# Tokens' transposition at full width, a second operand buffer in the tail, and the experts' biases as one fp32r product

## The chip, the cores and the metric

One core of a Trainium2 chip runs the whole kernel in one launch. The metric is the time of one execution on the device, in microseconds (us). Engines are called PE or TensorE (matmuls and transposes), DVE or VectorE, ACT or ScalarE, POOL or GpSimd, and SP (SyncE, which here only issues DMAs).

## What is computed

The input x is [32 images, 128 channels, 32x32 pixels] in float32. Two layers of two blocks each:

```
# layer 0
x = x + recurrence(layernorm over channels(x))     # batch norm, tanhshrink(W_in x), h = tanh(W_ih u + W_hh h + b), W_out h: 1024 steps, 32 images at once
t = tokens(x)
t = t + mixture(layernorm(t))                      # router softmax, best 2 of 8 experts, sum of p * (t @ expert_w + expert_b)
# layer 1
x = x + conv_rows(layernorm over channels(x))      # 32 rows in order, out = relu(conv9(row + previous out) + bias)
t = t + scan(layernorm(t))                         # Wx batch-normalised over all tokens, y = sigmoid(Wx + V y): 1024 steps
```

The experts' biases enter as gates (tokens x 8) times expert_b (8 x 128); the gates have two values per token that aren't zero.

## The kernel before, in words

The 1024 steps of the first recurrence are the backbone. A group is four steps (128 tokens: 4 pixels of 32 images); there are 256. `run(slot)` walks through 270 slots, one for each group, and in every slot each stage works on the group that is its `LAG` behind: `z` (input product) 0, `rnn` 1, `moe` 2, `put` 3, `conv` 11, `ln` 13, `wx` 14. So a slot in the middle holds four steps of the recurrence for one group, and router, experts, convolution and layernorm for older groups. The order of the work in a slot is written out by hand for each engine; a semaphore stands between any two engines that hand something over. Slots run in pairs (s = 0, then s = 1), in a hardware loop where the set of stages is the same (`segments`): 120 pairs in the middle of the kernel are one loop. A loop edge stands between s = 1 and the next s = 0.

PE order in a slot, with the step of the recurrence (`step(t)`, L855: 16 products with WHH, L863, then 8 with WIH for the next step, L851): step 0; first gap: tokens' transposition of the last block as a product with the identity in four quadrants (L886, waits for T3C), output product WOUT (L898), experts' biases as a product of the gates in four quadrants (L904, waits for GTX, adds to bT in PSUM); step 1; second gap: `wx` (L914) and `z` (L922); step 2; third gap: T1, the transposition of the tokens joined with the router (L931), and 14 or 13 taps of the convolution (L951); step 3; fourth gap: six products with the experts (L944) and three transpositions at full width (L976, L979, L980). Each step waits for `h_sb`, the transposed state H.

DVE order in a slot: H for step 0 (L642); statistics of the last layernorm (L651, L653); TC, the residual sum of the tokens (L660, waits for WOUT's `o_ps`, then for `xr_ld` and `moe_ps`, and its address is worked out from the loop's variable); experts 0 and 1 (L674, L672; they wait for ACC, which ACT copies from PSUM after the biases' product, L514); H; experts 2 to 5; LTOK (L686, waits for POOL's R3, L443); INP (L691); H; in one slot of each pair statistics of `wx` (L698); experts 6 and 7; the sum of the two accumulators (L703); two layernorms' statistics (L706 to L713), each answered by POOL (L451 to L458) and used in L716 and L720; the best two experts (L723 to L729); H; the gates (L733 to L746: GA, GB, their sum GP, GQ, GR); and GTX, the gates transposed (L749). ACT makes the tanh of each step (L507) behind whatever stands ahead of it, among this the exponential of the router (L531), which waits for L723.

POOL prepares the convolution's operands in the slots with s = 1: CI + Y (L430), CCH (L432, the high part), CCL (L434, the low part). There is one buffer of each. In slots with s = 0 it makes T3C = X + Y (L464), which needs Y, the convolution's result (ACT, L526).

After slot 258 no recurrence is left (`late`): slots 259 to 269, of which three pairs are a loop, hold the rest of the convolution, layernorm and `wx`, with `keep_warm` products (L797) between. DVE joins the batch norm's statistics in slot 267 (L647) and after the loop (L756). Then the second recurrence runs by itself (L1016).

Of the kernel before, what the change touches and what calls it, by code (L numbers as in the profile page):

```python
# [20 lines left out]
NE = 8  # L21
# [24 lines left out]

def metaformer(nc, x, w_inT, b_in, w_ihT, b_ih, w_hhT, b_hh, w_outT, b_out, gamma0, beta0,
# [8 lines left out]
    with ctx:  # L56
# [22 lines left out]
        EB4 = sb("EB4", [128, C])  # L79
# [30 lines left out]
        LTOK = sb("LTOK", [128, C])  # L110
        T3C = sb("T3C", [128, 2 * TOK])
        LC = sb("LC", [128, 2, TOK])
        MV5, MVD, MVQ = sb("MV5", [128, 2]), sb("MVD", [128, 1]), sb("MVQ", [128, 1])
        CCH, CCL = (sb(n, [128, 2 * IMGS, WW + 2 * PAD], F32R) for n in ("CCH", "CCL"))
# [3 lines left out]
        GTX = sb("GTX", [128, TOK])  # L118
# [42 lines left out]
        eb_zero, quad_ready = sem("eb_zero"), sem("quad_ready")  # L161
# [42 lines left out]
        late_weights = [(EB4[32 * q:32 * q + NE, :], expert_b) for q in range(4)]  # L204
# [11 lines left out]
        def run(body):  # L216
# [11 lines left out]
            return over  # L228

# [111 lines left out]
        def _(pool):  # L341
# [16 lines left out]
            nc.gpsimd.memset(CCH[:, :, :].bitcast(F32), 0.0)  # L358
            nc.gpsimd.memset(CCL[:, :, :].bitcast(F32), 0.0).then_inc(consts, 1)
# [7 lines left out]
                                    pattern=[[32, 4], [0, NE]], channel_multiplier=-1).then_inc(quad_ready, 1)  # L367

# [41 lines left out]
            nc.gpsimd.memset(Y[:, :, :], 0.0).then_inc(ys_zero, 1)  # L410

            pool.wait_ge(ys_zero, 1)

            def slot(i, s, on, nxt):
# [7 lines left out]
                if "conv" in on and first:  # L422
                    if "put" in on:
                        pool.wait_ge(xl_sb, n)
                    else:
# [3 lines left out]
                    ci = CI[:, :, :, :].rearrange("p a b w -> p (a b) w")[:, bass.ds((row & 1) * B + b0, 2 * IMGS), :]  # L429
                    nc.gpsimd.tensor_tensor(ci, ci, Y[:, bass.ds(b0, 2 * IMGS), :], ALU.add).then_inc(ci_sum, 1)  # L430
                    wait_first(pool, ci_sum, (q >> 1) + 1, pool_waits)
                    nc.gpsimd.tensor_copy(CCH[:, :, PAD:PAD + WW], ci).then_inc(cch_ready, 1)  # L432
                    wait_first(pool, cch_ready, (q >> 1) + 1, pool_waits)
                    nc.gpsimd.tensor_tensor(CCL[:, :, PAD:PAD + WW], ci, CCH[:, :, PAD:PAD + WW], ALU.subtract  # L434
                                            ).then_inc(cc_ready, 1)
# [3 lines left out]
                if "ln" in on:  # L439
# [3 lines left out]
                    nc.gpsimd.tensor_tensor(R3[:, :], V3[:, :], NHALF[:, 0:1], ALU.pow).then_inc(r3_ready, 1)  # L443
                if "moe" in on:
# [31 lines left out]
        def _(act):  # L476
# [24 lines left out]
            def slot(i, s, on, nxt):  # L501
# [9 lines left out]
                if "put" in on:  # L511
                    act.wait_ge(acc_ps, n + 1)
# [3 lines left out]
                if "z" in on:  # L516
                    act.wait_ge(z_ps, i + 1)
                    act.wait_ge(inp_ready, i)
                    for k in range(KI):
# [49 lines left out]
        def _(dve):  # L569
# [65 lines left out]
            def slot(i, s, on, nxt):  # L635
# [10 lines left out]
                if isinstance(i, int) and i == GROUPS + LAG["wx"] - 3:  # L646
                    nc.vector.bn_aggr(MV4[:, :], WXS[:, 0:GROUPS // 2 - 2, :].rearrange("p t s -> p (t s)"))  # L647
# [16 lines left out]
                def experts(es):  # L664

                    for e in es:
                        src = EPS_BANKS[e // 4][:, (e % 4) * C:(e % 4 + 1) * C]
                        acc = (ACC, ACC2)[e % 2]
                        if e >= 2:
                            dve.wait_ge(comb, NE * n + e - 1)  # L670
# [29 lines left out]
                if "put" in on:  # L700
                    experts(range(6, NE))
                    dve.wait_ge(comb, NE * n + NE)
# [28 lines left out]
                if "moe" in on:  # L731
# [10 lines left out]
                    nc.vector.tensor_tensor(GP[:, :], GA[:, :], GB[:, :], ALU.add).then_inc(g_ready, 1)  # L742
# [47 lines left out]
        def _(pe):  # L790
# [49 lines left out]
            def slot(i, s, on, nxt):  # L840
# [34 lines left out]
                if late and s == 1:  # L875
                    keep_warm(4)
# [202 lines left out]
```

## Time and profile before

| | us |
|---|---|
| median of 3 runs | 3831.07 (3830.43 to 3832.53) |
| profiled execution, own time | 3830.28 |
| its span | 3828.5 |
| PE busy | 3645.6 (95%) |
| DVE busy | 2462.5 (64%) |
| ACT busy | 1447.9 (38%) |
| POOL busy | 1357.7 (35%) |

Loading and normalising takes the first 140 us or so, the slots go to about 3196, the second recurrence takes the rest. A busy PE is not a PE at its peak: the ends of matmuls are modelled and they overlap, so the share of 95% doesn't say that PE sets the time.
### The profile page before, as it was taken

What the parts mean: (1) busy time and instruction counts of PE and PEld (TensorE: products, weight loads), DVE (VectorE), ACT (ScalarE), POOL (GpSimd) and SP (SyncE); (2) the same over time, 40 slices, a digit from 0 to 9 for tenths busy, and PEclk for the clock granted to TensorE, in tenths of its full rate; (3) what the DMA queues carried; (4) which work ended last, traced back from release to release, by engine and by line L of the source; (5) the groups of instructions that cost most, each with busy time, mean ns of one, the idle gap of its engine ahead of it and who ended that gap; (6) DMA issues with size and microseconds to landing.
All of it is one profiled execution on the core that took longest, in us unless ns stands there. A gap on an engine that the chain in (4) does not pass through costs nothing.

```text
span 3828.5 us, 228271 instructions
## 1 busy us (share of the span) xinstructions
PE 3645.6 (95%) x90768; PEld 3067.5 (80%) x90768; DVE 2462.5 (64%) x10716; ACT 1447.9 (38%) x5317; POOL 1357.7 (35%) x3151
## 2 busy tenths in 40 slices
PE   6799999999999999999999999999999988988987
PEld 5678989899898899888998889988899875444444
DVE  8777777777777777777777777777777762111111
ACT  8533333333333333333333333333333322333332
POOL 6434444444444444444444444444444441000000
PEclk8899999999999999999999999999999999999999
DMA  5100000000000000000000000000000000121112
GB/s 173 51 7 12 12 11 11 11 11 12 11 11 11 11 12 11 11 11 11 12 11 11 11 11 12 11 11 11 11 12 11 11 19 18 53 76 51 53 53 63
DMA packets 219010, 90.06 MB, mean 24 GB/s; under 512 B 139952, under 2 KB 205904, under 8 KB 218704
## 3 DMA queue, kind: packets, MB, share of 16 engines
q1 hardware_dynamic: 218832, 87.28, 8.8%
q8 instruction: 161, 2.64, 0.3%
q14 instruction: 17, 0.14, 0.0%
HBM read 53.70 MB, written 33.55 MB: 23 GB/s over the span
## 4 chain that ended last, share of the span: by engine, by line
PE 60%; DVE 18%; issue 11%; POOL 4%; ACT 3%; DVEq 3%; POOLq 0%; DMA 0%; ACTq 0%; SPq 0%
PE bank L863 16%; PE bank L851 7%; DVE ACC L674 6%; PE bank L898 6%; PE bank L951 6%; PE bank L1022 6%; PE bank L944 5%; PE bank L1006 5%; ACT Y L560 3%; POOL R L458 2%; PE bank L1030 2%; PE bank L922 1%; DVE H L642 1%; PE bank L886 1%; PE bank L931 1%
## 5 line engine op out<-in xcount | busy, mean ns | idle before, releaser
L863 PE MATMUL bank<-WHH,H 128*32 128x128 f32 x32768 | 1095.7, 274 | 33.6 <-DVE H L642 31.2
L863 PEld LDWEIGHTS bank<-WHH,H 128*32 128x32 f32 x32768 | 858.7, 110 | 133.4 <-DVE H L642 88.5
L851 PE MATMUL bank<-WIH,INP 128*32 128x128 f32 x16384 | 635.8, 273 | 1.5 <-DVE INP L691 1.5
L674 DVE SCALAR_TENSOR_TENSOR ACC<-bank,GR,ACC 128x128 f32<-128x128 f32 x1792 | 513.0, 333 | 0.8 <-ACT ACC L514 0.3
L851 PEld LDWEIGHTS bank<-WIH,INP 128*32 128x32 f32 x16384 | 469.0, 110 | 1.9 <-DVE INP L691 1.8
L1022 PEld LDWEIGHTS bank<-Y,VT 128*32 128x32 f32 x8192 | 162.7, 108 | 318.5 <-ACT Y L560 306.9
L531 ACT ACTIVATE EX<-MX 128x1 f32<-128x1 f32 x256 | 75.5, 295 | 815.7 <-DVE MX L723 815.7
L773 DVE TENSOR_SCALAR bank<-INP,SH 128x512 f32<-128x512 f32 x66 | 49.7, 754 | 505.6 <-ACT Y L560 505.6
L507 ACT ACTIVATE HTOK<-bank 128x128 f32<-128x128 f32 x1024 | 278.8, 272 | 244.9 <-PE bank L863 229.2
L560 ACT ACTIVATE Y<-bank 128x32 f32<-128x32 f32 x1024 | 202.0, 197 | 418.5 <-PE bank L1022 418.5
L1030 PE MATMUL bank<-INP 128*32 128x512 bf16 (+1 forms) x4096 | 351.1, 344 | 3.6 <-issue 3.6
L951 PE MATMUL bank<-CCH,CWL 128*128 128x256 f32 x1152 | 350.3, 304 | 2.2 <-DVE LTOK L686 2.2
L951 PE MATMUL bank<-CCH,CWH 128*128 128x256 f32 x1152 | 350.1, 304 | 1.5 <-DVE LTOK L686 1.5
L642 DVE STREAM_TRANSPOSE H<-HTOK 128x128 f32<-128x128 f32 x1024 | 313.6, 306 | 51.2 <-ACT HTOK L507 48.7
L951 PE MATMUL bank<-CCL,CWH 128*128 128x256 f32 x1152 | 339.6, 295 | 0.0
L1022 PE MATMUL bank<-Y,VT 128*32 128x32 f32 x8192 | 277.1, 207 | 59.0 <-issue 6.6
L451 POOL TENSOR_SCALAR V<-MV 128x1 f32<-128x1 f32 x256 | 56.7, 221 | 758.7 <-DVE MV L708 758.7
L496 ACT COPY bank<-BG 128x128 f32<-128x128 f32 x1026 | 276.1, 269 | 38.0 <-PE bank L831 5.8
L898 PE MATMUL bank<-H,WOUT 128*32 128x128 f32 x8192 | 270.5, 273 | 0.5 <-ACT LC L547 0.5
L1006 PE MATMUL bank<-XR,ACC 128*32 128x64 f32 x4032 | 266.0, 354 | 0.0
L660 DVE SCALAR_TENSOR_TENSOR TC<-bank,BOUT,XR 128x128 f32<-128x128 f32 x256 | 115.7, 452 | 196.7 <-PE bank L898 196.5
L441 POOL TENSOR_SCALAR V<-MV 128x1 f32<-128x1 f32 x256 | 57.0, 223 | 500.5 <-DVE MV L653 500.5
(157 smaller groups left out, 7361.9 us busy)
## 6 DMA issues: line engine op xcount, KB each, us to landing
CI<-in_x SPq DMA_DIRECT2D x64, 256.0 KB, 2.7
XR<-in_x SPq DMA_DIRECT2D x32, 512.0 KB, 4.7
lt_rows<-LC SPq DMA_DIRECT2D x256, 64.0 KB, 1.6
XR<-lt_rows SPq DMA_DIRECT2D x32, 512.0 KB, 3.6
out<-X SPq DMA_DIRECT2D x8, 2048.0 KB, 10.1
WHH<-in_w_hhT SPq DMA_DIRECT2D x1, 1024.0 KB
X<-in_conv_w SPq DMA_DIRECT2D x1, 576.0 KB
WIH<-in_w_ihT SPq DMA_DIRECT2D x1, 512.0 KB
```

The lines of the kernel that those rows point to most:

```text
L496: nc.scalar.copy(bPRE[t % 2][:, 0:128], BG[:, :]).then_inc(bias_ready, 1)
L507: nc.scalar.activation(HTOK[:, :], bPRE[t % 2][:, 0:128], ACT.Tanh).then_inc(tanh_done, 1)
L560: nc.scalar.activation(YS[:, w, :], bank[w // 16][:, (w % 16) * B:(w % 16 + 1) * B], ACT.Sigmoid).then_inc(y2, 1)
L642: nc.vector.transpose(H[:, 1 - s, :, t, :], HTOK[:, :].rearrange("p (k i) -> p k i", k=KH)).then_inc(h_sb, 1)
L674: ins = nc.vector.scalar_tensor_tensor(acc[:, :], src, GR[:, e:e + 1], acc[:, :], ALU.mult, ALU.add)
L851: mm(pre[B * j:B * j + B, 0:128].rearrange("p (k i) -> p k i", k=KH), INP[:, par, k, t * B:(t + 1) * B], of_group(WIH[:, k, :], j), start= ...
L863: last = mm(bPRE[t % 2][B * j:B * j + B, 0:128].rearrange("p (k i) -> p k i", k=KH), H[:, ph, k, pt, :], of_group(WHH[:, k, :], j), start= ...
L898: last = mm(bM[m, 0:TOK], WOUT[:, k, m], H[:, s, k, :, :].rearrange("p s b -> p (s b)"), start=(k == 0), stop=(k == KH - 1), skip_group_ch ...
L951: last = mm(bC[:, 0:2 * TOK].rearrange("p (b w) -> p b w", w=WW), w4[:, at * C:(at + 1) * C], tok[:, :, at:at + WW], start=(k == 0), stop= ...
L1006: last = mm(bank[h][m, at:at + PIECE * B].rearrange("p (w b) -> p w b", b=B), FWST[:, m], src, start=False, stop=True, skip_group_check=True)
L1022: last = mm(bank[w // 16][m, (w % 16) * B:(w % 16 + 1) * B], VT[:, m], YS[:, (w - 1) % WW, :], start=False, stop=True, skip_group_check=True)
L1030: mm(bank[6][m, 0:WARM if piece is None else WARM_PIECE], ZERO[:, m], ZERO[:, 0:WARM if piece is None else WARM_PIECE], start=True, stop=True)
```

## The change

- Tokens' transposition: L886's four quadrants become one transposition at full width, moved from the first gap of its slot to the end of the slot before.
- Experts' biases: L904 goes. The gates are written as 24 columns, spread over four quadrants of partitions: high part, low part, high part (G3, rounded to fp32r); expert_b is loaded three times into each quadrant (12 DMAs instead of 4) and POOL turns it once into high and low rows (EBX). ACT copies the transposed gates to fp32r (GTXR). One fp32r product in the third gap, ahead of T1, writes bM[128:256], and DVE adds it to ACC2 with an instruction of its own ahead of experts 6 and 7.
- ACT's copy of ACC no longer waits for the biases.
- Tail: CCH and CCL get a second half; from slot 259 on POOL makes the next pair's operands a pair ahead; pairs from 128 on aren't a loop any more; the statistics are joined in slot 259 instead of 267; other counts of `keep_warm`.

```diff
@@ segments
-        if out and kind[p] == kind[out[-1][0]]:
+        if out and p < GROUPS // 2 and kind[p] == kind[out[-1][0]]:
@@ loads and constants
-        late_weights = [(EB4[32 * q:32 * q + NE, :], expert_b) for q in range(4)]
+        late_weights = [(EB4[32 * q + NE * c:32 * q + NE * c + NE, :], expert_b) for q in range(4) for c in range(3)]
+        COMBS = NE + 1
+        LATE = GROUPS + LAG["put"]
+        LATE_L, LATE_PAIR, EARLY = LATE - LAG["ln"], (LATE - LAG["conv"]) // 2, (LATE - LAG["wx"]) // 2
@@ POOL, once
+            link(nc.gpsimd.tensor_copy(EBX[:, :], EB4[:, :]))
+            link(nc.gpsimd.tensor_tensor(EB4[:, :], EB4[:, :], EBX[:, :], ALU.subtract))
+            link(nc.gpsimd.tensor_scalar(EB4[:, :], EB4[:, :], ROWL, None, ALU.mult))
+            link(nc.gpsimd.tensor_scalar(EBX[:, :], EBX[:, :], ROWH, None, ALU.mult))
+            nc.gpsimd.tensor_tensor(EBX[:, :], EBX[:, :], EB4[:, :], ALU.add).then_inc(ebx_ready, 1)
@@ POOL, new function
+            def operands(j, b0, row, half):
+                ci = CI[:, :, :, :].rearrange("p a b w -> p (a b) w")[:, bass.ds((row & 1) * B + b0, 2 * IMGS), :]
+                nc.gpsimd.tensor_tensor(ci, ci, Y[:, bass.ds(b0, 2 * IMGS), :], ALU.add).then_inc(ci_sum, 1)
+                wait_first(pool, ci_sum, j + 1, pool_waits)
+                nc.gpsimd.tensor_copy(CCH[:, half, :, PAD:PAD + WW], ci).then_inc(cch_ready, 1)
+                wait_first(pool, cch_ready, j + 1, pool_waits)
+                nc.gpsimd.tensor_tensor(CCL[:, half, :, PAD:PAD + WW], ci, CCH[:, half, :, PAD:PAD + WW], ALU.subtract
+                                        ).then_inc(cc_ready, 1)
@@ POOL, slot
-                if "conv" in on and first:
+                if "conv" in on and first and not (is_late(i) and q >> 1 > LATE_PAIR):
...
+                    operands(q >> 1, b0, row, 0)
...
+                if is_late(i) and "conv" in on and first and q + 2 < GROUPS:
+                    j = (q >> 1) + 1
+                    pool.wait_ge(conv_ps, j - 1)
+                    operands(j, (j % (PER_ROW // 2)) * 2 * IMGS, j // (PER_ROW // 2), (j - LATE_PAIR) % 2)
@@ ACT, slot, between steps 0 and 1
-                    act.wait_ge(acc_ps, n + 1)
+                    act.wait_ge(gt_sb, n + 1)
+                    act.wait_ge(acc_ps, n)
+                    nc.scalar.copy(GTXR[:, :], GTX).then_inc(gtr_ready, 1)
+                    act.wait_ge(t1_ps, n + 1)
                     act.wait_ge(t23_ps, n)
                     nc.scalar.copy(ACC[:, :], bT[:, 0:C]).then_inc(acc_sb, 1)
@@ DVE, slot
-                if isinstance(i, int) and i == GROUPS + LAG["wx"] - 3:
-                    nc.vector.bn_aggr(MV4[:, :], WXS[:, 0:GROUPS // 2 - 2, :].rearrange("p t s -> p (t s)"))
+                if is_late(i) and i == LATE:
+                    nc.vector.bn_aggr(MV4[:, :], WXS[:, 0:EARLY, :].rearrange("p t s -> p (t s)"))
...
                 if "put" in on:
+                    dve.wait_ge(acc_ps, n + 1)
+                    dve.wait_ge(comb, COMBS * n + 6)
+                    nc.vector.tensor_tensor(ACC2[:, :], ACC2[:, :], bM[:, TOK:2 * TOK], ALU.add).then_inc(comb, 1)
                     experts(range(6, NE))
...
-                    nc.vector.tensor_tensor(GP[:, :], GA[:, :], GB[:, :], ALU.add).then_inc(g_ready, 1)
+                    nc.vector.tensor_tensor(GP[:, :], GA[:, :], GB[:, :], ALU.add)
+                    nc.vector.tensor_tensor(G3.rearrange("p (c e) -> p c e", e=NE)[:, 0:3:2, :],
+                                            GA[:, None, :].to_broadcast([128, 2, NE]),
+                                            GB[:, None, :].to_broadcast([128, 2, NE]), ALU.add).then_inc(g_ready, 1)
                     dve.wait_ge(g_ready, o + 1)
-                    nc.vector.tensor_tensor(GQ[:, :, 0:NE], QUAD[:, :, :], GP[:, None, :].to_broadcast([128, 4, NE]),
-                                            ALU.mult).then_inc(gq_ready, 1)
+                    nc.vector.tensor_tensor(G3[:, NE:2 * NE], GP[:, :], G3[:, 0:NE], ALU.subtract).then_inc(g3_ready, 1)
                     nc.vector.tensor_scalar(GR[:, :], GP[:, :], R1[:, 0:1], None, ALU.mult).then_inc(gr_ready, 1)
+                    dve.wait_ge(g3_ready, o + 1)
+                    nc.vector.tensor_tensor(GQ[:, :, 0:3 * NE], QUAD[:, :, 0:1].to_broadcast([128, 4, 3 * NE]),
+                                            G3[:, None, :].to_broadcast([128, 4, 3 * NE]), ALU.mult).then_inc(gq_ready, 1)
                     dve.wait_ge(gq_ready, o + 1)
-                    dve.wait_ge(acc_ps, o)
-                    nc.vector.transpose(GTX[:, :], GQ[:, :, :].rearrange("p q e -> p (q e)")).then_inc(gt_sb, 1)
+                    dve.wait_ge(gtr_ready, o)
+                    dve.wait_ge(inp_ready, i + 1 if "z" in on else GROUPS)
+                    nc.vector.transpose(GTX, GQ[:, :, :].rearrange("p q e -> p (q e)")).then_inc(gt_sb, 1)
@@ PE, slot, first gap
-                if "ln" in on:
-                    pe.wait_ge(t3c_ready, (l >> 1) + 1)
...
-                    for m in groups:
-                        last = mm(tok[m, :], T3C[:, half + m.start:half + m.stop], IDN, start=late,
-                                  stop=True, skip_group_check=True)
-                    last.then_inc(t4_ps, 1)
...
-                if "put" in on:
-                    pe.wait_ge(gt_sb, n + 1)
-                    for m in groups:
-                        last = mm(bT[m, 0:C], GTX[:, m], EB4[:, :], start=False, stop=True, skip_group_check=True)
-                    last.then_inc(acc_ps, 1)
@@ PE, slot, third gap, ahead of T1
+                if "put" in on:
+                    pe.wait_ge(gtr_ready, n + 1)
...
+                    mm(bM[:, TOK:2 * TOK], GTXR[:, :], EBX[:, :], start=True, stop=True, skip_group_check=True
+                       ).then_inc(acc_ps, 1)
@@ PE, slot, end
+                if "ln" in nxt:
+                    if late and s == 0:
+                        keep_warm(4)
+                    pe.wait_ge(t3c_ready, ((l + 1) >> 1) + 1)
...
+                    part = TOK * ((1 - s + LAG["ln"]) % 2)
+                    mm(tokens_at(1 - s, nxt), T3C[:, part:part + TOK], IDN, start=("put" not in nxt), stop=True,
+                       is_transpose=True, skip_group_check=True).then_inc(t4_ps, 1)
```

## Rows read from the trace of the kernel before

**Rows 1.** Waits, 400 to 3000 us: who waited for whom, us, times, longest.
```profile
DVE TC L660 <- PE bank L898: 172.1, 222, 0.9
...
PEld bank L863 <- DVE H L642: 64.1, 223, 0.4
```

**Rows 2.** Timeline of PE, one pair of slots: start, us, what, count, idle before.
```profile
2004.13 1.08 PE L863 MATMUL bank<-WHH,H 128*32 128x128 f32 x32
...
2015.44 0.27 PE L979 MATMUL bank<-IDRW,ACC 128*128 128x128 f32 x1
2015.54 0.27 PE L980 MATMUL bank<-IDRW,ACC 128*128 128x128 f32 x1
2015.97 1.08 PE L863 MATMUL bank<-WHH,H 128*32 128x128 f32 x32 [0.16 <-DVE H L642]
...
2017.31 0.40 PE L886 MATMUL bank<-IDRW,T3C 128*32 128x128 f32 x8
2017.53 1.06 PE L898 MATMUL bank<-H,WOUT 128*32 128x128 f32 x32
2018.40 0.40 PE L904 MATMUL bank<-EB,GTX 128*32 128x128 f32 x8
```

**Rows 3.** Timeline of PE, start of the pair after it.
```profile
2027.48 0.75 PE L863 MATMUL bank<-WHH,H 128*32 128x128 f32 x20
```

**Rows 4.** Timeline of DVE, the same pair.
```profile
2004.55 0.29 DVE L739 TENSOR_SCALAR GB<-IOTA,IXF,G 128x8 f32<-128x8 f32 x1
...
2007.44 0.45 DVE L660 SCALAR_TENSOR_TENSOR TC<-bank,BOUT,XR 128x128 f32<-128x128 f32 x1 [0.88 <-PE bank L898]
...
2008.56 1.08 DVE L674 SCALAR_TENSOR_TENSOR ACC<-bank,GR,ACC 128x128 f32<-128x128 f32 x4
...
2015.61 0.31 DVE L642 STREAM_TRANSPOSE H<-HTOK 128x128 f32<-128x128 f32 x1
...
2017.17 0.30 DVE L749 STREAM_TRANSPOSE GTX<-GQ 128x128 f32<-128x128 f32 x1
2017.80 0.31 DVE L642 STREAM_TRANSPOSE H<-HTOK 128x128 f32<-128x128 f32 x1 [0.33 <-ACT HTOK L507]
...
2018.44 0.18 DVE L653 BATCH_NORM_AGGREGATE MV<-ST 128x2 f32<-128x6 f32 x1 [0.15 <-DVE ST L651]
2019.30 0.45 DVE L660 SCALAR_TENSOR_TENSOR TC<-bank,BOUT,XR 128x128 f32<-128x128 f32 x1 [0.67 <-PE bank L898]
```

**Rows 5.** Chain of waits behind TC: start, us, what.
```profile
2006.81 0.10 DVEq L656
```

**Rows 6.** Sequencer's instructions at the loop edge: op, ns, first and last start.
```profile
L226 DVEq ALU_OP  x1: 40/40/40, 2017.3 to 2017.3; - x1
...
L226 DVEq FUSED_REGOPS  x1: 85/85/85, 2017.7 to 2017.7; - x1
```

**Rows 7.** Sequencer's instruction behind GB (L739).
```profile
L741 DVEq ALU_OP  x1: 40/40/40, 2004.6 to 2004.6; - x1
```

**Rows 8.** Groups of DVE instructions, 400 to 3000 us: busy us, mean ns.
```profile
L703 DVE TENSOR_TENSOR ACC<-ACC 128x128 f32<-128x128 f32 x223 | 65.1, 292 | 7.7
...
L744 DVE TENSOR_TENSOR GQ<-QUAD,GP 128x32 f32<-128x32 f32 x223 | 43.0, 193 | 7.6
```

**Rows 9.** Timeline of POOL, R3.
```profile
2008.97 0.57 POOL L443 TENSOR_TENSOR R<-V,NHALF 128x1 f32<-128x1 f32 x1
```

**Rows 10.** Timeline of ACT, tail: first of four results Y.
```profile
3151.70 0.47 ACT L526 ACTIVATE Y<-bank,CB 128x256 f32 x1 [2.66 <-PE bank L951]
```

**Rows 11.** Timeline of ACT, tail: last of the four.
```profile
3186.51 0.47 ACT L526 ACTIVATE Y<-bank,CB 128x256 f32<-128x256 f32 x1 [2.59 <-PE bank L951]
```

**Rows 12.** Chain of waits, tail.
```profile
3154.64 0.72 POOL CI L430
...
3157.17 1.78 PE bank L951 x14
```

**Rows 13.** Chain of waits, end of the tail.
```profile
3186.32 3.47 DVE MV L647
```

More of the change, by code:

```diff
@@ L78, in metaformer @@
         VT = sb("VT", [128, C])
-        EB4 = sb("EB4", [128, C])
+        EBX = sb("EBX", [128, C], F32R)
         RB = sb("RB", [128, NE])
@@ L110, in metaformer @@
         LTOK = sb("LTOK", [128, C])
+        EB4 = LTOK
         T3C = sb("T3C", [128, 2 * TOK])
         LC = sb("LC", [128, 2, TOK])
+        ROW4 = LC[:, 0, 0:4 * NE].rearrange("p (q e) -> p q e", q=4)
+        ROW2, ROWL, ROWH = LC[:, 1, 0:2], LC[:, 1, 2:3], LC[:, 1, 3:4]
         MV5, MVD, MVQ = sb("MV5", [128, 2]), sb("MVD", [128, 1]), sb("MVQ", [128, 1])
-        CCH, CCL = (sb(n, [128, 2 * IMGS, WW + 2 * PAD], F32R) for n in ("CCH", "CCL"))
+        CCH, CCL = (sb(n, [128, 2, 2 * IMGS, WW + 2 * PAD], F32R) for n in ("CCH", "CCL"))
         GP = sb("GP", [128, NE])
@@ L117, in metaformer @@
         GQ = sb("GQ", [128, 4, 32])
-        GTX = sb("GTX", [128, TOK])
+        G3 = STX[:, 0, :, :].rearrange("p j s -> p (j s)").bitcast(F32R)
+        GTX, GTXR = TH[:, 0, :], sb("GTXR", [128, TOK], F32R)
         GR = sb("GR", [128, NE])
@@ L873, in slot @@
                 step(0)
-                late = "ln" in on and "put" not in on
-                if late and s == 1:
-                    keep_warm(4)
-                if "ln" in on:
-                    pe.wait_ge(t3c_ready, (l >> 1) + 1)
-                    if late:
-                        pe.wait_ge(comb_done, GROUPS)
-                    else:
-                        pe.wait_ge(y_ready, q >> 1)
-                    tok = tokens_at(s, on)
-                    half = TOK * ((s + LAG["ln"]) % 2)
-                    for m in groups:
-                        last = mm(tok[m, :], T3C[:, half + m.start:half + m.stop], IDN, start=late,
-                                  stop=True, skip_group_check=True)
-                    last.then_inc(t4_ps, 1)
+                late = is_late(i)
                 if "moe" in on:
@@ L927, in slot @@
                     pe.wait_ge(tc_ready, o + 1)
+                if "put" in on:
+                    pe.wait_ge(gtr_ready, n + 1)
+                    if isinstance(n, int) and n == 0:
+                        pe.wait_ge(ebx_ready, 1)
+                    mm(bM[:, TOK:2 * TOK], GTXR[:, :], EBX[:, :], start=True, stop=True, skip_group_check=True
+                       ).then_inc(acc_ps, 1)
+                if "moe" in on:
                     if "put" in on:
@@ L934, in slot @@
                 second, split = (s + LAG["conv"]) % 2, 14
+                half = ((q >> 1) - LATE_PAIR) % 2 if late else 0
+                if late and q == 2 * LATE_PAIR:
+                    keep_warm(8)
                 if "conv" in on and not second:
@@ L951, in taps @@
                         last = mm(bC[:, 0:2 * TOK].rearrange("p (b w) -> p b w", w=WW), w4[:, at * C:(at + 1) * C],
-                                  tok[:, :, at:at + WW], start=(k == 0), stop=(k == 3 * TAPS - 1))
+                                  tok[:, half, :, at:at + WW], start=(k == 0), stop=(k == 3 * TAPS - 1))
                     return last
@@ L955, in slot @@
                     pe.wait_ge(l_tok, l + 1)
-                if late and s == 1:
-                    keep_warm(4)
+                if late and "conv" not in on:
+                    keep_warm(6)
                 if "conv" in on and second:
@@ L964, in slot @@
                 step(3)
+                if "put" in on:
+                    pe.wait_ge(comb_done, n + 1)
                 if "moe" in on:
-                    if "put" in on:
-                        pe.wait_ge(comb_done, n + 1)
                     pe.wait_ge(tcl_ready, o + 1)
```

40 lines of the change are left out of this document (25 added, 15 removed).

## The prediction

> **What bounds the kernel now.** I read the waits of the middle of the kernel first, then the timelines of PE and DVE over one pair of slots, then the chain of waits. The busy share says PE. The waits say more: in all 223 slots between 400 and 3000 us the first weight load of the recurrence waited for H, DVE's transposition, 0.29 us each time (64.1 / 223) [rows 1]. The pair shows it. Step 0 of the slot with s = 1 starts at 2004.13, the next step 0 at 2015.97, the one after it at 2027.48 [rows 2, 3]: a long slot of 11.84 us and a short one of 11.51. The last H of the long slot starts on DVE at 2015.61 and PE 0.36 later [rows 2, 4], while PE's last product had started at 2015.54; products of that kind stand 0.10 apart. At the end of the short slot the margin is small, since L980 ends about there too. So the way round a slot is: step 0 on PE, the products up to the end of WOUT (L898), then TC on DVE, then DVE in order down to the last H, 2007.44 to 2015.61 = 8.17 us [rows 4], then 0.36 us to step 0. 3.31 + 8.17 + 0.36 = 11.84. What PE does after WOUT isn't on it.
>
> Two pieces of it are the sequencer's. Behind WOUT's end DVE's sequencer starts at 2006.81 on TC's counts and address, and TC runs at 2007.44 [rows 4, 5]: 0.63 us. At the loop edge, between GTX and the first H of the short slot, its work starts at 2017.3, when GR has ended, and H runs at 2017.80 [rows 4, 6]: 0.5 us.
>
> There are 242 full slots (14 to 255), 121 pairs. I work out a pair and multiply.
>
> **Transposition out of the first gap.** L886 starts at 2017.31 and WOUT at 2017.53 [rows 2]: WOUT ends 0.22 us earlier. TC can follow by as much, if nothing else holds it. The new transposition costs PE about 0.10 in the fourth gap (spacing of L979 and L980), beside DVE's gate chain: nothing on the path.
>
> **Biases out of the first gap.** L904 starts at 2018.40, so step 1 could start 0.22 earlier besides, but it stands behind WOUT, and TC doesn't wait for it. Worth 0 on the path. The one fp32r product costs PE about as much as one transposition, in the third gap, in which PE has room once the first gap is 0.44 shorter. No row shows such a product of 128 columns. At worst it takes what L904 took, 0.22, and PE would still have 2 x 0.22 - 0.22 - 0.10 = 0.12 less per slot than before; so it costs nothing there either.
>
> **The new addition on DVE.** It stands ahead of experts 6 and 7, in the middle of the 8.17 us, and nothing hides it: DVE is in order, and the sum of the accumulators, both layernorms and the router stand behind it. By the nearest rows: four of the experts' instructions, which read PSUM, take 1.08 us and start (1.08 - 0.33) / 3 = 0.25 apart [rows 4]; L703 takes 0.292, all in SBUF [rows 8]. I take 0.26; below it can't be under 0.2 (L703 less the same overlap), above 0.34 if nothing overlaps. Its wait for the product is over before: the product starts some 1.4 us behind step 2, and DVE comes to the addition after the H that follows.
>
> **The longer gates.** Between GP and GTX stood one dependent instruction, GQ, of 32 columns, 0.193 us [rows 8]. Now there are G3, its difference, and GQ of 96 columns. G3 overlaps GP (+0.08), the difference is one more dependent small instruction (+0.20), GQ grows by 64 columns at (292 - 193) / 96 = 1.03 ns each (+0.07): GTX starts 0.35 later. Bounds 0.25 and 0.45. What is late next differs between the slots:
> - Long slot: the first H moves from 0.27 behind the old GTX by 0.35, and the statistics behind it too. TC's sequencer work then starts about 0.03 after WOUT's earlier end. TC gains 0.22 - 0.03 = 0.19.
> - Short slot: the sequencer comes to the loop edge when GTX has been released (2017.17 + 0.35 = 2017.52, before 2017.3), so H moves from 2017.80 to about 2018.05, and L653 from 2018.44 to 2018.69 [rows 4, 6]. TC's 0.63 us can't start before about 2018.73; before, WOUT's end let them start at 2018.67. TC comes 0.05 later than 2019.30 instead of 0.22 earlier.
>
> One more clip: POOL's R3 ends at 2008.97 + 0.57 = 2009.54 [rows 9] and LTOK starts where experts 2 to 5 let it, 2008.56 + 1.08 less the overlap, which is the same moment. POOL's chain there starts from ACT's copies behind L980, which come about 0.17 earlier. I let 0.15 of the long slot's 0.19 stand.
>
> Long slot: -0.15 + 0.26 = +0.11. Short: +0.05 + 0.26 = +0.31. The pair +0.42, times 121 = +51 us.
>
> **A rule weighed.** At GB the sequencer's next instruction, L741, which needs nothing, starts at 2004.6 [rows 7], not before GB itself at 2004.55 [rows 4]: the sequencer stood still while GB waited for its semaphore. The Trainium skill (Perfetto Trace Analysis, DVE / Act Engine Instruction) says that the sequencer is ready for the next instruction once it has pushed one into the hardware wait queue, with its semaphores still open. By that rule the loop edge's work would not wait for GTX; what it would make of the sum is a rival below. The row speaks against it.
>
> **Start and slots 3 to 13.** Eight more small DMAs and six small POOL instructions lie at the start, POOL's five on EBX between normalising and a gather that PE doesn't need before the second slot: 0 to 1 us. In the slots without `ln` nothing is taken out before WOUT, and the addition comes in: 0 to 3 us. I put +1 for both.
>
> **The tail.** Four results Y start from 3151.70 to 3186.51 [rows 10, 11]: 34.8 us for three pairs, 11.6 each. In it POOL's CI + Y starts at 3154.64 and the convolution at 3157.17 [rows 12], so 2.5 us go by on operands that could have been made before; and the loop's addresses go with the loop. The new pair: Y, T3C and one transposition, about 2; `wx` 0.4; 14 taps 1.78 [rows 12]; LTOK's transposition, the next one, ACT's LC and `wx`, about 1.3; 13 taps about 1.8: 7.3. Three pairs save 3 x 4.3 = 13. The 3.47 us of L647 [rows 13] leave the last chain, partly hidden: 2 more. Together 15; the bounds are 8 (POOL's own work sets a pair at some 9.5) and 19.
>
> **Sum.** +51 + 1 - 15 = +37 on the profiled execution's own 3830.3 (span 3828.5): 3867. That execution lies 0.8 under the median of the runs, 3831.1, so the predicted median is 3868. I don't correct further.
>
> **Rivals.**
> - PE sets the slot after all. For: 95% busy, and at the end of the short slot L980 is as late as the last H. Then every slot gets 0.44 less and 0.22 more, 242 x -0.22 = -53, and 15 from the tail: 3763. It decides if DVE has at least 0.5 us of air per slot that I don't see. Against: the weight load's wait in all 223 slots. A half of it would be 3800. Together 0.13.
> - DVE's growth is mostly covered: the addition costs its low bound of 0.2 and WOUT's 0.22 arrives in both slots whole. The pair is then +-0.05, 121 pairs at most 6, less 15: 3822 to 3838, say 3830. For: bounds allow it. Against: the loop edge. Chance 0.14.
> - The sequencer runs ahead of waiting instructions. Then the short slot's H waits only for GR, 0.08 later, and TC gains 0.15 there too: the pair is 2 x 0.11 = +0.22, +27 + 1 - 15: 3844. Chance 0.11. That is the result of the rule of the Trainium skill named above.
> - The tail's second buffer doesn't do what it says, because POOL or the clock of a thinner PE sets the pair: +51 + 1 - 0: 3883. Chance 0.07.
> - My forecast, 3868: 0.55.
>
> A measurement of this kernel tells 0.2% (7.7 us) from no change. Faster holds the first rival and a share of the second (0.13 + 0.03 = 0.16), no change the rest of the second and a little of the third (0.13), slower the rest, 0.71. The likeliest case has its own range of 3846 (pair +0.25, tail -15) to 3890 (pair +0.55, tail -8). The range that should hold 8 in 10 reaches down to the second rival: 3829 to 3888.
>
> **What would show it.** In the profile after: the short slot's first H about 0.25 later against step 0 and TC no earlier; the long slot's TC 0.15 to 0.2 earlier; an addition of 0.3 us ahead of experts 6 and 7; slots of about 11.95 and 11.8; the weight load of step 0 waiting for H in every slot, longer than before; Y of the tail about 7.5 apart. I am wrong if step 0 comes right behind the last transposition without a wait (then PE sets the time), if the slots stay at 11.84 and 11.51, or if TC moves by the full 0.22 in both.

## The result, and the profile after

The changed kernel takes 3858.34 us (median of four runs, 3854.49 to 3858.96), the kernel before 3831.32 (3830.43 to 3832.53): ratio 1.0068, interval 1.0051 to 1.0086. It is slower by 27 us. The forecast was 3868, +37. The profiled execution of after is also its fastest, 3854.49 (span 3852.7); against the 3830.28 of before it is +24.2, and the accounting below is made between these two. In the rows of after, GTX has the name of the buffer that it now shares, TH, and G3 that of STX.

The page of after: the span, the busy times, the bytes of instructions, and the group of step 0's weight loads.
```profile
span 3852.7 us, 222410 instructions
PE 3659.0 (95%) x87186; PEld 2995.8 (78%) x87186; DVE 2579.3 (67%) x11484; ACT 1508.7 (39%) x5573; POOL 1359.0 (35%) x3162
...
q8 instruction: 160, 2.62, 0.3%
...
L913 PEld LDWEIGHTS bank<-WHH,H 128*32 128x32 f32 x32768 | 842.9, 109 | 238.3 <-DVE H L681 203.4
```

Two of the waits of after, 400 to 3000 us, which answer to [rows 1]: us in total, times, longest.
```profile
PEld bank L913 <- DVE H L681: 165.6, 550, 0.5
...
DVE TC L699 <- issue: 113.1, 219, 0.5
```

The weight loads of the recurrence wait more than twice as often and as long for H as before. Taken apart by step, the trace has 220 of these waits at step 0 (73.6 us), 110 at step 1 (31.6) and 219 at step 2 (60.2); before, all 223 were at step 0 (64.1). At step 0 alone it is 0.33 us a slot against 0.29. TC's wait is now put down to its own engine's issue in every slot, where it had been WOUT's bank. That means two things: in the short slot DVE's sequencer comes later than WOUT's result; in the long slot TC still moves with WOUT (below, with short gates, the first H there is 0.31 earlier and TC stays at 3.10).

The mean of 0.29 hid something in the kernel before. Its weight loads over one pair of slots, those that waited for H: the first stands behind a long slot, the second behind a short one.
```profile
2015.97 0.81 PEld L863 LDWEIGHTS bank<-WHH,H 128*32 128x32 f32 x32 [0.40 <-DVE H L642]
...
2027.48 0.81 PEld L863 LDWEIGHTS bank<-WHH,H 128*32 128x32 f32 x32 [0.17 <-DVE H L642]
```
As medians it is 0.40 behind the long slots and 0.17 behind the short ones (after: 0.50 and 0.17). And 0.17 is what the row also shows where PE's own work sets the slot, as the experiment with the statistics does in both slots; its waits, 400 to 3000 us:
```profile
PEld bank L879 <- DVE H L656: 37.5, 227, 0.2
```
So a wait for H in all 223 slots was no sign that DVE sets the short slot.

DVE's timeline of after over one pair of slots, the short one from step 0 at 2040.81, the long one from 2052.54; it answers to [rows 4].
```profile
2042.06 0.25 DVE L794 TENSOR_TENSOR GQ<-QUAD,STX 128x96 f32<-128x96 f32 x1
2042.34 0.31 DVE L799 STREAM_TRANSPOSE TH<-GQ 128x128 f32<-128x128 f32 x1
2042.85 0.31 DVE L681 STREAM_TRANSPOSE H<-HTOK 128x128 f32<-128x128 f32 x1 [0.19 <-issue]
...
2044.17 0.45 DVE L699 SCALAR_TENSOR_TENSOR TC<-bank,BOUT,XR 128x128 f32<-128x128 f32 x1 [0.49 <-issue]
...
2047.34 0.26 DVE L744 TENSOR_TENSOR ACC<-ACC,bank 128x128 f32<-128x128 f32 x1
2047.52 0.60 DVE L715 SCALAR_TENSOR_TENSOR ACC<-bank,GR,ACC 128x128 f32<-128x128 f32 x2
...
2052.18 0.31 DVE L681 STREAM_TRANSPOSE H<-HTOK 128x128 f32<-128x128 f32 x1
...
2054.08 0.31 DVE L799 STREAM_TRANSPOSE TH<-GQ 128x128 f32<-128x128 f32 x1
2054.31 0.27 DVE L681 STREAM_TRANSPOSE H<-HTOK 128x128 f32<-128x128 f32 x1
...
2055.64 0.45 DVE L699 SCALAR_TENSOR_TENSOR TC<-bank,BOUT,XR 128x128 f32<-128x128 f32 x1 [0.54 <-issue]
...
2057.87 0.41 DVE L727 TENSOR_SCALAR LTOK<-bank,MV,R 128x128 f32<-128x128 f32 x1
```

POOL's R3 of the long slot; it answers to [rows 9].
```profile
2057.27 0.57 POOL L473 TENSOR_TENSOR R<-V,NHALF 128x1 f32<-128x1 f32 x1
```

PE's timeline of after, the same short slot; it answers to [rows 2].
```profile
2040.81 1.08 PE L913 MATMUL bank<-WHH,H 128*32 128x128 f32 x32 [0.27 <-DVE H L681]
...
2046.86 0.33 PE L963 MATMUL bank<-EBX,GTXR 128*128 128x128 f32 x1
2047.02 0.45 PE L969 MATMUL bank<-IDRW,TC 128*128 128x136 f32 x2
...
2052.23 0.27 PE L1021 MATMUL bank<-IDRW,ACC 128*128 128x128 f32 x1
2052.34 0.27 PE L1029 MATMUL bank<-IDRW,T3C 128*128 128x128 f32 x1
2052.54 1.08 PE L913 MATMUL bank<-WHH,H 128*32 128x128 f32 x32
```

GTX (TH) starts 1.53 behind step 0 where it ran 1.20 behind it. The first H of the short slot is 2.04 behind step 0 (before 1.83), TC 3.36 (before 3.33); in the long slot TC is 3.10 (before 3.31). The addition runs 0.26 and pushes the next expert by 0.18. At the end of the short slot step 0 comes 0.36 behind H and 0.20 behind the new transposition: both ways arrive together there, since 0.20 behind the last product is where step 0 stands when PE alone holds it, and 0.37 behind H where H alone does. They did so before, too, in a row that I had not weighed enough. PE's timeline of the kernel before, the start of the last product of its short slot, which [rows 3] follows:
```profile
2027.28 0.27 PE L980 MATMUL bank<-IDRW,ACC 128*128 128x128 f32 x1
```
From there it was also 0.20 to step 0. As medians of all slots it is 0.21 in the short slot and 0.44 in the long one, before; 0.21 and 0.53 after.

The slots, as medians over some 110 pairs of each timeline (us behind step 0; later numbers of slots are such medians). The last six kernels are those of the experiments below:
```
                short: H1    TC   step2 step3  H4    slot | long: H1   TC   step2 step3  H4    slot | pair
before                 1.82 3.32  4.61  8.13 11.14 11.506 |      1.46 3.32  4.61  8.24 11.49 11.855 | 23.36
after                  2.04 3.36  4.61  8.27 11.38 11.749 |      1.77 3.10  4.34  8.11 11.56 11.925 | 23.67
transposition alone    1.82 3.14  4.39  7.94 10.96 11.419 |      1.46 3.10  4.39  8.03 11.38 11.747 | 23.17
no addition            2.05 3.37  4.62  8.28 11.17 11.757 |      1.56 3.10  4.34  8.11 11.34 11.708 | 23.47
short gates            1.82 3.14  4.39  8.05 11.16 11.528 |      1.46 3.10  4.34  8.11 11.56 11.925 | 23.45
no product             2.05 3.37  4.62  8.16 11.17 11.647 |      1.66 3.10  4.34  8.00 11.35 11.713 | 23.36
two additions          2.05 3.37  4.61  8.27 11.71 12.076 |      1.78 3.10  4.34  8.12 11.76 12.126 | 24.20
statistics later       1.72 3.10  4.39  7.91 10.92 11.393 |      1.46 3.10  4.39  8.03 11.05 11.513 | 22.91
```
H1, H4: start of the slot's first and last H. A slot in which H sets the end is H4 + 0.37; where it is longer than that, PE's work sets it.

Where the 24.2 us come from: the first H starts 1.3 us earlier; up to slot 13 3.2 us are lost; the 121 pairs after it lose 37.6 (0.31 each); from the last H (3163.95, before 3124.51) to the first result of the second recurrence it is 67.5 us, before 82.1, so the tail gives 14.6; the second recurrence is 0.7 shorter. -1.3 + 3.2 + 37.6 - 14.6 - 0.7 = 24.2.

The tail's part on ACT's timeline of after, which answers to [rows 10, 11]: two results that stand together.
```profile
3192.56 0.48 ACT L565 ACTIVATE Y<-bank,CB 128x256 f32<-128x256 f32 x1 [2.48 <-PE bank L992]
3199.76 0.47 ACT L565 ACTIVATE Y<-bank,CB 128x256 f32<-128x256 f32 x1 [2.48 <-PE bank L992]
```

And the chain of waits between them, which answers to [rows 12].
```profile
3193.24 0.73 POOL T3C L498
...
3194.02 0.33 PE bank L1029
3194.34 0.36 PE bank L945 x8
3194.70 1.99 PE bank L992 x14
3196.68 0.30 PE bank L1017
3197.01 0.27 ACT LC L586
...
3197.42 0.43 PE bank L945 x8
3197.85 1.89 PE bank L992 x13
```
No CI + Y stands between T3C and the convolution: 7.20 us from one Y to the next, 7.3 forecast.

### The profile page after: what moved, and what is told of

Its sections match the earlier page's. It is cut to its first block and busy times, and to the rows that moved or that the text cites. A ratio compares the mean times of both kernels' runs of the same rounds, so it can differ in the third digit from the quotient of the medians.

```text
span 3852.7 us, 222410 instructions
## 1 busy us (share of the span) xinstructions
PE 3659.0 (95%) x87186; PEld 2995.8 (78%) x87186; DVE 2579.3 (67%) x11484; ACT 1508.7 (39%) x5573; POOL 1359.0 (35%) x3162
## 3 DMA queue, kind: packets, MB, share of 16 engines
q8 instruction: 160, 2.62, 0.3%
## 5 line engine op out<-in xcount | busy, mean ns | idle before, releaser
L913 PEld LDWEIGHTS bank<-WHH,H 128*32 128x32 f32 x32768 | 842.9, 109 | 238.3 <-DVE H L681 203.4
L985 PE MATMUL bank<-EWH,TCH 128*128 128x512 f32 x512 | 229.3, 448 | 0.0
```

Of the source, the lines that this page charges most:

```text
L913: last = mm(bPRE[t % 2][B * j:B * j + B, 0:128].rearrange("p (k i) -> p k i", k=KH), H[:, ph, k, pt, :], of_group(WHH[:, k, :], j), start= ...
```

## The experiments

Theory V: the way over DVE sets both slots, as forecast. Its first rival P: PE's work sets the slot. The ratios are to the kernel before, which took 3830.8 us beside the first four experiments and 3831.0 beside the other four; steps between experiments are differences of medians. Each edit is shown by its main lines; "..." stands for what is left out.

**The transposition alone**, moved from the first gap to the slot's end in the kernel before.
```diff
-                    for m in groups:   # first gap, four quadrants
-                        last = mm(tok[m, :], T3C[:, half + m.start:half + m.stop], IDN, start=late,
...
+                if "ln" in nxt:        # end of the slot
...
+                    mm(tokens_at(1 - s, nxt), T3C[:, part:part + TOK], IDN, start=("put" not in nxt), stop=True,
+                       is_transpose=True, skip_group_check=True).then_inc(t4_ps, 1)
```

> Kernel before with one part of the change: the tokens' transposition at full width, at the end of the slot before; biases and tail as before. Theory V (a slot is as long as the way step 0, WOUT, TC, then VectorE in order to the last H; TensorE's own stream is a second way that is nearly as long in the short slot): TC comes 0.2 earlier in the long slot, of which R3 lets about 0.12 through, and 0.15 earlier in the short one, where TensorE's 0.10 for the new transposition clips it to 0.09; the pair 23.36 - 0.21 = 23.15, times 121 = -25: about 3806. Theory P (TensorE's stream alone sets the time): 0.22 - 0.10 less in every slot, 242 times = -29: about 3802. The two differ in the trace: V has the long slot at 11.73 with step 0 waiting for H, P has both slots shorter by 0.12 and no wait. Rival (the start of the transposition waits for T3C at the end of the short slot): slots not shorter, 3831.

Measured: 3808.0 us (3801.0 to 3810.8), ratio 0.994 (0.9923 to 0.9956). TC came 0.18 earlier in the short slot and 0.22 in the long one: without the gates' growth the loop edge takes only 0.04 of it. H4 of the short slot came 0.18 earlier, the slot only by 0.09: step 0 then stands 0.20 behind the moved transposition and 0.46 behind H. PE's way had gained 0.22 at step 2 and lost about 0.1 at the slot's end. So the move is worth 23 us, and it puts the short slot under PE's bound. The time alone doesn't tell V (3806) from P (3802). The long slot does: it fell by the 0.11 that H4 fell, with step 0 still 0.37 behind H and 0.44 behind the last product.

**After without the addition** (the product stays).
```diff
-                    nc.vector.tensor_tensor(ACC2[:, :], ACC2[:, :], bM[:, TOK:2 * TOK], ALU.add).then_inc(comb, 1)
```

> Kernel after, with VectorE's addition of the biases' product left out (the experts' biases are missing in the output); the product itself, the longer gates and all else stay. The addition takes 0.18 to 0.21 of VectorE's time in each slot after. Theory V1 (VectorE alone sets both slots): -0.21 in 242 slots = -51: about 3807, slots 11.72 and 11.54. Theory V2 (in the short slot TensorE's stream from step 2 on is just as long, with the product and the transposition added to the third and fourth gap): only the long slot gets shorter, pair -0.21, times 121 = -25: about 3833, slots 11.72 and 11.75. Theory P (TensorE alone): no change, 3858.

Measured: 3828.36, ratio 0.9994 (0.9984 to 1.0004). The long slot fell by 0.217, the short one not at all. PE's end of the short slot and the start of the next one, in this kernel:
```profile
2033.07 0.27 PE L1026 MATMUL bank<-IDRW,T3C 128*128 128x128 f32 x1
2033.28 1.08 PE L910 MATMUL bank<-WHH,H 128*32 128x128 f32 x32
```
And DVE's last H before it.
```profile
2032.70 0.31 DVE L681 STREAM_TRANSPOSE H<-HTOK 128x128 f32<-128x128 f32 x1
```
Step 0 could have come 0.37 behind H, at 2033.07, and came 0.21 later; it followed the transposition by the 0.21 that it also has in after. So V with H alone (3807) and P alone (3858) both fail, and the forecast with two ways (3833) is 5 us off. There are two ways through the short slot, of one length in after: one over DVE's second half, one over PE's third and fourth gap.

**After with gates of 8 columns**, no G3, no difference (the low parts of gates and biases are left out of the product).
```diff
-                    nc.vector.tensor_tensor(G3[:, NE:2 * NE], GP[:, :], G3[:, 0:NE], ALU.subtract).then_inc(g3_ready, 1)
...
-                    nc.vector.tensor_tensor(GQ[:, :, 0:3 * NE], QUAD[:, :, 0:1].to_broadcast([128, 4, 3 * NE]),
...
+                    nc.vector.tensor_tensor(GQ[:, :, 0:NE], QUAD[:, :, :], GP[:, None, :].to_broadcast([128, 4, NE]),
```

> Kernel after, with the gates as before (GP and GQ of 8 columns; G3 and its difference left out, so the low part of the gates is missing in the biases' term); product, addition and tail stay. GTX comes 0.35 earlier. Theory V: in the long slot nothing changes (TC there waits for WOUT), 11.93; in the short slot the first H comes about 0.24 earlier, TC about 0.15, the third H and with it step 2 too, so both ways get shorter by 0.15 to 0.18: 11.58; times 121 = -18 to -22: about 3838. Rival (the loop edge's sequencer work hides the longer gates, or TC has another gate): no change, 3858. Rival (the gates cost in both slots): -0.3 per pair or more, 3820.

Measured: 3830.89, ratio 0.9996 (0.9987 to 1.0006). The short slot fell by 0.221, its first H went back to 1.82 and its TC to 3.14; the long slot stayed at 11.925, though its first H came 0.31 earlier. So the gates' length costs 0.22 in the slot behind the loop edge, on PE's way as on DVE's, and nothing in the other. That the edge is the reason is argued from this difference of the slots; the last experiment shows a part of it. The gain is 27 us where theory V had 20.

**After with the biases as before**: the transposition and the tail alone. The edit is that of the last experiment, the addition goes as in the second one, GTX gets its own buffer again and ACT no longer copies it, and
```diff
-                    mm(bM[:, TOK:2 * TOK], GTXR[:, :], EBX[:, :], start=True, stop=True, skip_group_check=True
-                       ).then_inc(acc_ps, 1)
+                    for m in groups:   # first gap, behind WOUT
+                        last = mm(bT[m, 0:C], GTX[:, m], EB4[:, :], start=False, stop=True, skip_group_check=True)
```

> Kernel after with the biases undone: four-quadrant product in the first gap, four loads, gates of 8 columns and no addition, as before the change; transposition at full width and the tail's second operand buffer stay. Theory V: slots as in the run with the transposition alone (23.15 a pair, -25) and the tail as in the kernel after (-15): about 3791, faster than both kernels, and the biases' part then cost 3858 - 3791 = 67. Theory P: the biases' part took 0.22 off TensorE's first gap and put 0.27 into the others, so undoing it gives 242 x 0.05 = 12: about 3846. Rival (the tail's gain hangs on the biases' part): 3806.

Measured: 3794.98 (3793.0 to 3796.2), ratio 0.9904 (0.9888 to 0.9921). With the first experiment this splits the change by medians: transposition 3808.0 - 3830.8 = -23, tail 3795.0 - 3808.0 = -13, biases 3858.3 - 3795.0 = +63. The slots say the same of the biases: the pair is 23.16 here, 0.51 under after, times 121 = 62. P had 3846 for this kernel, V 3791.

**After without addition and product** (the biases are left out). The addition goes as in the second experiment, and
```diff
-                    mm(bM[:, TOK:2 * TOK], GTXR[:, :], EBX[:, :], start=True, stop=True, skip_group_check=True
-                       ).then_inc(acc_ps, 1)
```

> Kernel after, with VectorE's addition and TensorE's fp32r product both left out (the experts' biases are missing in the output); longer gates, ACT's copy GTXR, transposition and tail stay. It tells whether TensorE's stream was what held the short slot when the addition alone was left out (11.76, last H to step 0 0.585). Theory V2 (two ways, the longer one sets a slot): the short slot falls by the product's 0.17 to 11.58 and VectorE's way (11.54) is just below it; the long slot stays at 11.71, set by VectorE; the pair 23.465 - 0.17 = 23.29, times 121 = -21: about 3807. Rival (the short slot is held by something else, POOL or ACT): no change, 3828.

Measured: 3820.75, ratio 0.9973 (0.9962 to 0.9985); expected 3807, a miss in size. The short slot fell by 0.11 and the long one by nothing, step 3 of the short slot from 8.28 to 8.16. So the product costs PE's way 0.11, less than its spacing of 0.16 to T1 and far from nothing; and the rest of PE's growth over the transposition alone, 11.647 - 11.419 = 0.23, is the late first H, which passes through TC and the second H to step 2 (4.62 against 4.39). I had put that on DVE's way alone. Not all of the miss is the product's: the 121 pairs of the profiled execution save 12.7 us against the kernel without the addition, but its first H comes 3.2 later and it loses 4.0 behind the last H, where the granted clock is 0.83 from 3100 to 3150 us (0.92 without the addition alone).

**After with a second addition** of the same operands (the biases enter twice).
```diff
+                    dve.wait_ge(comb, COMBS * n + 7)
+                    nc.vector.tensor_tensor(ACC2[:, :], ACC2[:, :], bM[:, TOK:2 * TOK], ALU.add).then_inc(comb, 1)
```

> Kernel after, with the addition made twice, one behind the other (the biases enter the output twice). The second depends on the first and so costs its whole length, about 0.26 + 0.04 = 0.30. Theory V (VectorE's way has no air in either slot): both slots 0.30 longer, 12.23 and 12.05, 242 x 0.30 = +73: about 3931. Rival (air in the short slot behind TensorE): +0.30 in the long slot alone, +36: 3894. Theory P: no change.

Measured: 3936.98, ratio 1.0274 (1.0256 to 1.0291). The short slot grew by 0.33, the long one by 0.20. The second addition waits for the first and starts 0.30 behind it. From the third H to the last one both slots grew by 0.33: work on DVE ahead of experts 6 and 7 reaches the last H whole. In the long slot the third H comes 0.13 earlier than in after, because POOL's R3 ends 0.32 earlier against step 0 (4.98, after 5.29) and no longer holds LTOK. The 242 full slots so give 64 us where 242 x 0.30 = 73 had been expected; that the time came near the expected 3931 is luck, since the start gave the rest. Up to slot 13 this kernel lost 13 us more than after, and there the granted clock differs. Windows of it: stretch, its length, busy PE, PEld, DVE, ACT, POOL, granted clock, DMA's share, GB/s.
```profile
150.00:200.00 50.00, 44.76 (x1193) 38.13 (x1189) 28.57 (x125) 16.66 (x61) 8.37 (x22) 0.93 0.01 3
200.00:250.00 50.00, 41.66 (x909) 35.65 (x901) 31.22 (x144) 14.62 (x54) 9.89 (x26) 0.86 0.00 0
```
The same of after.
```profile
150.00:200.00 50.00, 43.64 (x1201) 36.79 (x1193) 32.01 (x145) 18.23 (x68) 10.31 (x27) 1.00 0.01 3
200.00:250.00 50.00, 43.08 (x1139) 35.68 (x1135) 37.14 (x166) 18.57 (x68) 11.36 (x30) 1.00 0.07 11
```
Six slots in a row (4 to 9 of the recurrence) took 13.0 to 13.5 us there where after's take 11.0 to 11.5: 12 us, of which the second addition's own part is at most 0.33 a slot. In one of them step 0's 32 products took 1.93 us, behind 1.49 idle; after has the same idle time, 1.49, ahead of that step and then takes 1.08. Why the clock fell in the one and not in the other stays open.

**Statistics of `wx` in DVE's wait**, on the fourth experiment's kernel: moved from ahead of experts 6 and 7, where only the long slot has them, to DVE's wait for R2.
```diff
-                if "wx" in on and s != LAG["wx"] % 2:        # ahead of experts 6 and 7
-                    dve.wait_ge(wx_ps, w + 1)
-                    nc.vector.bn_stats(WXS[:, bass.ds((w >> 1) & (GROUPS // 2 - 1), 1), :].rearrange("p t s -> p (t s)"),
...
+                    (the same lines)
                 if "put" in on:
                     dve.wait_ge(r2_ready, n + 1)
```

> The kernel with transposition and tail and with the biases as before (3795), and VectorE's statistics of wx (once a pair, 0.39 us, 0.31 of the way) moved from ahead of experts 6 and 7 to where VectorE waits for POOL's R2, 0.58 us. Theory V2: VectorE's way in the long slot gets 0.31 shorter and TensorE's stream, which ends at 11.50, takes over: long slot 11.50 to 11.55, short slot 11.42 as it was; pair -0.2 to -0.24, times 121 = -24 to -29: about 3768, the fastest of all. Rival (the statistics are late for wx in the next slot, or hold up XLT): no gain or a loss, 3795 or more.

Measured: 3762.29 (3759.4 to 3763.9), ratio 0.9818 (0.9801 to 0.9834): the fastest of all, 69 us under before, 96 under after and 33 under the fourth experiment, for which 24 to 29 had been expected. DVE's timeline of it shows the instruction in time that the engine had idle:
```profile
2026.99 0.43 DVE L728 BATCH_NORM_STATS2 WXS<-bank 128x256 f32 x1 [0.16 <-issue]
...
2029.40 0.31 DVE L656 STREAM_TRANSPOSE H<-HTOK 128x128 f32<-128x128 f32 x1
```
PE's timeline of it, the end of that slot, which is the long one.
```profile
2029.67 0.27 PE L994 MATMUL bank<-IDRW,T3C 128*128 128x128 f32 x1
2029.87 1.08 PE L879 MATMUL bank<-WHH,H 128*32 128x128 f32 x32
```
Step 0 stands 0.20 behind the transposition and 0.47 behind H, and so in both slots: here PE sets both, at 11.39 and 11.51. In the long slot H4 came 0.33 earlier and the slot only 0.23.

**Half the loop edges**: after, with two pairs of slots in a turn of the loop.
```diff
-                        with eng.Fori(p0, p0 + n) as p:
-                            pair(p, 2 * p0)
+                        with eng.Fori(0, n // c) as k:
+                            for u in range(c):
+                                pair(k * c + (p0 + u), 2 * p0)
```

> Kernel after, with two pairs of slots in one turn of the loop in the middle (60 turns instead of 120), so that every other short slot has no loop edge before it; nothing else changes. Theory V: without the edge the first H starts at 1.77 instead of 2.04 as in the long slot, TC about 0.17 earlier, and both ways with it: every other short slot 11.58 instead of 11.75, 60 x 0.17 = -10: about 3848. Rival (what makes H late in the short slot is not the edge's sequencer work): no change, 3858. Rival (the larger loop body costs time to fetch at each turn): slower than 3858.

Measured: 4062.67, ratio 1.0599 (1.0581 to 1.0616), a plain miss (3848 expected; slower than 3858 had been a rival). The page of it, the row of the instructions' queue (packets, MB, share):
```profile
q8 instruction: 813, 13.32, 1.4%
```
And its waits, 1000 to 3000 us.
```profile
PEld bank L915 <- issue: 105.3, 42, 4.2
PE bank L915 <- issue: 95.7, 40, 4.0
```
The bytes of instructions go from 2.62 to 13.32 MB, and PE then stands idle for up to 4.2 us with nothing to wait for that the profile shows, 42 times in 2000 us; in after no wait for issue in that stretch is longer than 0.54. A turn of two pairs takes 50.9 us on average where two pairs of after take 47.3; sixty turns make up all of the loss. Bytes and waits together point to the loading of instructions, the rival that had been named; no run here varies that alone.

What the edge itself costs can still be read, in the short slots that have none before them and no such wait. DVE's timeline of one, whose step 0 starts at 1538.09:
```profile
1539.87 0.27 DVE L683 STREAM_TRANSPOSE H<-HTOK 128x128 f32<-128x128 f32 x1
1540.06 0.26 DVE L692 BATCH_NORM_STATS2 ST<-bank 128x6 f32<-128x128 f32 x1
1540.83 0.18 DVE L694 BATCH_NORM_AGGREGATE MV<-ST 128x2 f32<-128x6 f32 x1 [0.51 <-DVE ST L692]
1541.50 0.44 DVE L701 SCALAR_TENSOR_TENSOR TC<-bank,BOUT,XR 128x128 f32<-128x128 f32 x1 [0.49 <-issue]
```
The first H stands at 1.77 (median of 53) as in the long slot, where after has 2.04 behind an edge: the edge holds H, as expected. But TC stands at 3.41 and the slot is 11.79, not the expected 11.58, since MV starts 0.77 behind ST where after has 0.41 in both slots. Nothing in the rows accounts for these 0.36. So halving the edges saved nothing even there, and what TC would gain without an edge and without this gap isn't shown.

## Why the prediction was right, point by point

- **What bounds the kernel.** Right for the long slot: DVE's growth made step 0's weight load wait longer, and taking the addition away gave 0.22 back (second experiment). The sentence "What PE does after WOUT isn't on it" failed for the short slot. Its margin, which I called small, was nothing: both ways were equally long. The 223 waits of 0.29 were a mean of 0.40 and 0.17, and 0.17 is also shown where PE sets the slot. The sign that I had named for being wrong, step 0 right behind the last transposition without a wait, was badly chosen for the same reason: in the short slot it does come 0.21 behind, with a wait listed.
- **Transposition out of the first gap.** Right in size: TC -0.22 in the long slot (forecast -0.19), and 0.11 at the slot's end. "Nothing on the path" failed for the short slot, where these 0.11 lie on PE's way.
- **Biases, "it costs nothing there either".** Failed for the short slot. The spacing of 0.16 lies under my 0.22, but the 0.12 that PE "would still have" less counted PE's work and not PE's way: the first gap's 0.44 lies ahead of step 2, which waits for the second H, and that for TC. Behind step 2 PE has the product and the transposition more: step 3 +0.14, the end +0.24. On DVE's way TC gives 0.04 and the addition 0.21: +0.24 as well, so the short slot's sum came out by luck, though I had followed one way only.
- **The addition.** +0.26 was too much: 0.18 to the next expert, 0.21 to 0.22 at the last H. It is 0.26 long and overlaps the expert behind it by 0.08, as the experts do. I took the distance of the experts, which are 0.34 long themselves, and should have taken that overlap off the shorter length of L703, which was the low bound of 0.2.
- **The longer gates.** GTX +0.35 forecast, 0.33 measured in the pair above; first H of the short slot +0.25 forecast, +0.22 measured; TC there +0.05 forecast, +0.04 measured. The third experiment took the cause away: H went back to 1.82, and TC to 3.14, as in the kernel with the transposition alone.
- **The clip at R3.** R3 ended at 2057.84 and LTOK started at 2057.87; in the long slots LTOK stands 0.04 behind R3's end before and after alike. The clip is there, and larger than forecast: TC comes 0.22 earlier and the third H 0.12, where I had let 0.15 of 0.19 stand. With the 0.19 that the way from the third H to the last one grew, the slot is 0.07 longer.
- **The pair.** +0.42 forecast, +0.31 measured: short +0.24 (forecast +0.31), long +0.07 (+0.11). The addition's size, 0.045 too much in each slot, is most of the miss; 121 times 0.11 is 13 us, the miss of the sum on the profiled execution, 3867 against 3854.5.
- **Start and slots 3 to 13.** +1 forecast; start -1.3, slots +3.2; the second recurrence gave 0.7 that I had not counted.
- **The tail.** -15 forecast, -14.6 measured. A pair of it took 7.20 (forecast 7.3); the convolution's 14 and 13 taps took 1.99 and 1.89 where I had 1.78 and 1.8, and the rest was shorter.
- **The rivals.** PE sets the slot: refuted for the long slot; in the short slot PE's way was as long as DVE's, and it never gave the gain that this rival promised, since the product and the transposition lie on it. Growth covered: the addition did lie near its low bound, but WOUT's 0.22 did not arrive at TC in the short slot, and R3 took a part of it in the long one. Its figures were also summed wrongly: 3831 less 15, give or take 6, is 3810 to 3822, not 3822 to 3838, so the range's low end of 3829 lies above this rival's times and not among them. The sequencer running ahead: the first H would have moved by 0.08 and moved by 0.22. The rule behind it (the Trainium skill, Perfetto Trace Analysis, DVE / Act Engine Instruction) doesn't agree with this trace, nor with the third experiment, in which the shorter gates brought H 0.22 forward again. The tail's buffer did what it says.

## What to carry to other kernels

Count each edit along every way through the slot whose margin is under the edit's size, not along the one that waits last today: work taken from PE ahead of a wait gives nothing to PE's work behind the wait. A listed wait is not a margin: compare it with what the same row shows in a slot that the other engine sets (0.17 here). An instruction put into DVE's order cost a slot its start-to-start distance, and moving 0.4 us of statistics into a wait that DVE had anyway gained 33 us, more than the transposition (23) or the tail (13). Behind a loop edge a later instruction was paid for in large part (0.22 of 0.34 us), in the slot without an edge not at all.

## What had not been expected of the hardware

Doubling the loop's body multiplied the instruction bytes by five (2.62 to 13.32 MB) and cost 204 us, and an instruction without an edge before it came 0.36 us late for no reason that the rows show. One fp32r product of 128 columns stands 0.16 ahead of the next product, and its removal gave 0.11 to the slot that PE set. A granted clock of 0.93 and 0.86 in two 50 us stretches of the start, with one more DVE instruction per slot, went with slots longer by 12 us in all, and I have no cause for it.
